# Alignment rows: last column passed on by a TensorE product and a ScalarE copy, rows handed on in three pieces per chunk

**Trace summary.** How to read it: one execution, slowest core, us unless ns; L and a number is a source line. 1 busy time by engine, 2 the same in 40 slices (tenths; PEclk the granted TensorE clock), 3 DMA queues, 4 the chain that set the end, 5 groups by cost and what they waited for, 6 DMA issues and landing times. The chain is left out here.

```text
span 664.6 us, 6763 instructions; the slowest of 8 cores (659.1 to 664.6 us)
## 1 busy us (share of the span) xinstructions
PE 383.4 (58%) x1485; PEld 226.7 (34%) x1486; DVE 486.5 (73%) x1286; ACT 306.7 (46%) x687; POOL 301.4 (45%) x172
## 2 busy tenths in 40 slices
PE   2289899489580438677686778697766220000322
PEld 1157677347340324343433343444332120000111
DVE  4368778448576197988888897979796569995554
ACT  1257767224133558575866858575853220000011
POOL 5303500070041059697897889796989300001000
PEclk9769899859695858988998988887988765555555
DMA  3494000000000262507070606133340000001000
GB/s 84 118 303 130 3 1 2 1 0 1 0 0 2 45 210 54 201 19 237 2 254 0 234 21 194 62 104 153 79 176 0 1 8 2 0 6 14 1 0 8
DMA packets 23899, 45.40 MB, mean 68 GB/s; under 512 B 7354, under 2 KB 13619, under 8 KB 23731
## 3 DMA queue, kind: packets, MB, share of 16 engines
q1 hardware_dynamic: 23219, 44.82, 21.8%
q10 hardware_dynamic: 640, 0.16, 0.2%
HBM read 42.49 MB, written 0.39 MB: 65 GB/s over the span
## 5 line engine op out<-in xcount | busy, mean ns | idle before, releaser
L1510 POOL TENSOR_TENSOR m_read<-m_state,m_c_rep 128x1024 f32<-128x1024 f32 x64 | 149.1, 2351 | 27.6 <-DVE m_state L1495 27.5
L1426 PE MATMUL bank<-m_read,ident 128*128 128x512 f32 x256 | 135.6, 672 | 29.8 <-POOL m_read L1510 29.8
L1456 ACT ACTIVATE bank<-bank,w_a 128x256 f32<-128x256 f32 x256 | 101.8, 455 | 39.8 <-DVE m_state L1495 39.3
L1475 POOL TENSOR_TENSOR m_inp<-m_u_kept,m_b_rep 128x1024 f32<-128x1024 f32 x40 | 93.5, 2345 | 41.2 <-DMA m_b_rep<-m_rows 30.7
L1495 DVE TENSOR_TENSOR_SCAN m_state<-bank,m_state,m_inp 128x256 f32<-128x256 f32 x128 | 84.7, 729 | 10.1 <-ACT bank L1456 9.1
L1495 DVE TENSOR_TENSOR_SCAN m_state<-bank,m_inp 128x256 f32<-128x256 f32 x128 | 77.5, 670 | 13.6 <-POOL m_read L1510 7.0
L1426 PEld LDWEIGHTS bank<-m_read,ident 128*128 128x128 f32 x256 | 51.6, 212 | 93.5 <-issue 47.2
L448 DVE TENSOR_REDUCE s_top<-bank 128x1 f32<-128x512 f32 x64 | 43.9, 686 | 14.6 <-PE bank L395 13.4
L529 ACT ACTIVATE s_prob<-bank,s_shift 128x512 f32<-128x512 f32 x64 | 43.9, 687 | 22.7 <-DVE s_shift L455 22.6
L2105 PE MATMUL bank<-db_follow,db_below 77*77 77x512 f16 x2 | 1.3, 633 | 78.1 <-DVE db_follow L2048 76.1
L426 PE MATMUL bank<-s_probt,s_vpad 128*128 128x128 f32 x320 | 43.3, 285 | 0.0
(11 more groups left out here) (425 smaller groups left out, 775.6 us busy)
## 6 DMA issues: line engine op xcount, KB each, us to landing
m_b_rep<-m_rows SPq DMA_DIRECT2D x32, 512.0 KB, 9.8
m_c_rep<-m_rows SPq DMA_DIRECT2D x32, 512.0 KB, 9.1
w_taps<-in_mb_conv SPq DMA_DIRECT2D x1, 2048.0 KB
w_in_w<-in_mb_in SPq DMA_DIRECT2D x1, 1024.0 KB
s_k<-kparts SPq DMA_DIRECT2D x6, 128.0 KB
s_q<-qparts SPq DMA_DIRECT2D x6, 128.0 KB
w_out_w<-in_mb_out SPq DMA_DIRECT2D x1, 512.0 KB
w_xp_w<-in_mb_xp SPq DMA_DIRECT2D x1, 384.0 KB
```

The lines of the kernel that those rows point to most:

```text
L1426: done = pe.matmul(self.chip.bank[:, SUM, :], self.chip.ident[:], m.read[:, q % READS, n % PAIR].rearrange("p c t -> p (c t)"), start=(n = ...
L1456: last = a.activation(self.half(DECAY + at % DECAYS, c), m.step[:, c], ACT.Exp, scale=m.w.a[:, k // CHUNKS, c, n:n + 1])
L1475: return eng.tensor_tensor(lanes(m.inp[:, q % INPUTS]), u.unsqueeze(1).broadcast_to([P, PAIR, NCH, CH]), over_channels(m.b_rep, p), ALU.mult)
L1510: g.tensor_tensor(m.read[:, q % READS], lanes(m.state[:, p]), over_channels(m.c_rep, p), ALU.mult)\
```

**Timings so far.**

| | us |
|---|---|
| time, median of 3 runs | 667.92 |
| lowest and highest | 666.39 to 669.74 |
| the profiled execution's own time | 666.45 |
| its span, slowest of 8 cores | 664.6 |
| the other cores' spans | 659.1 to 664.3 |
| first to last scan of the cost rows, starts | 544.7 to 601.2 |
| VectorE busy in the 27 us from 544 to 571 | 25.26 |
| VectorE busy from 602 to 610 | 0.19 |

**Task.**

```python
D = _pairwise_euclidean(small, large)          # 77 x 512
def _dtw_cost(D):
    row0 = jnp.cumsum(D[0])
    def row_step(prev_row, d_row):
        first = d_row[0] + prev_row[0]
        def col_step(left, inp):
            d_ij, up, diag = inp
            r = d_ij + jnp.minimum(jnp.minimum(up, left), diag)
            return (r, r)
        _, rest = lax.scan(col_step, first, (d_row[1:], prev_row[1:], prev_row[:-1]))
        row = jnp.concatenate([first[None], rest])
        return (row, row)
    _, rows = lax.scan(row_step, row0, D[1:])
    return jnp.concatenate([row0[None], rows], axis=0)
...
i_idx, j_idx, valid = _backtrack(R, T_small, T_large)
contrib = small[i_idx] * valid[:, None].astype(small.dtype)
expanded = jnp.zeros((T_large, d), dtype=small.dtype).at[j_idx].add(contrib)
...
x = x + _L1_xattn_ref(ctx_1024, _layernorm(x, axis=-1))
x = x + _L1_ffn_ref(_layernorm(x, axis=-1), L1_ffn_w_gate, L1_ffn_w_up, L1_ffn_w_down)
```

**Change tried.** The shuffle is gone. A product on TensorE with a shifted unit matrix (`next_lane`, made once from `ident`) takes the last column of a row from lane p to lane p + 1 in PSUM, for lane 0 from lane 31, which holds `BIG`. ScalarE copies the result to column 0, two steps ahead. Three PSUM slots are used in turn. The rows of a chunk are handed on in three pieces, of 32, 32 and 13 rows. The sync queue issues 44 of the 48 transfers, and the ScalarE queue the last four of those into `above`, after its last copy.

```diff
--- before.py
+++ after.py
@@ -1782,9 +1782,14 @@
 STEPS = CTX + DELAY * (NC - 1)
 OWN = S // SHARERS
 DPIECES = 4
+SLOTS_OUT = 3
+LAST = 4
 CBLOCKS = S // P
 
 STRIDE = 3
+
+
+PIECES = ((0, 32), (32, 64), (64, CTX))
 BIG = 1e30
 
 
@@ -1859,6 +1864,7 @@
                     out = bank[0:CTX, 1 + n, 0:S // DPIECES]
                     pe.matmul(out, ones[:], sq[:, cols(n)], start=True, stop=False)
                     pe.matmul(out, ct[:], xnt[:, cols(n)], start=False, stop=True).then_inc(s["prod"], 1)
+                costs.tensor(pe)
 
             @block.scalar
             def _(a):
@@ -1920,38 +1926,66 @@
         self.here_cost, self.above = here_cost, above
         sb = lambda n, shape, dt=F32: chip.sb(ctx, "dc_" + n, shape, dt)
         self.least, self.first = sb("least", [NC, 2, CW]), sb("first", [NC, 1])
-        names = ("set", "least", "row", "passed", "stored", "own_set", "own_x")
+        self.next_lane = sb("next_lane", [LANES, NC])
+        names = ("set", "least", "row", "next_lane", "moved", "passed", "stored", "own_set", "own_x")
         self.s = {n: chip.sem("dc_" + n) for n in names}
 
-    def hand_on(self, eng, c, to):
+    def hand_on(self, eng, c, rows, to):
         here_cost, above, cost, s = self.here_cost, self.above, self.cost, self.s
 
-        at = slice(1 + DELAY * c, 1 + DELAY * c + CTX)
         cols = slice(1 + c * CW, 1 + (c + 1) * CW)
+        first, end = rows
+        at = 1 + DELAY * c
+        eng.wait_ge(s["row"], DELAY * c + end)
         if to == "here":
-            eng.dma_start(here_cost[:, cols], cost[c:c + 1, at, 1:]).then_inc(s["stored"], 16)
+            eng.dma_start(here_cost[first:end, cols], cost[c:c + 1, at + first:at + end, 1:]).then_inc(s["stored"], 16)
         else:
-            eng.dma_start(above[1:CTX, cols], cost[c:c + 1, at.start:at.stop - 1, 1:]).then_inc(s["stored"], 16)
+
+            end = min(end, CTX - 1)
+            eng.dma_start(above[1 + first:1 + end, cols], cost[c:c + 1, at + first:at + end, 1:])\
+                .then_inc(s["stored"], 16)
 
     def sync(self, sp):
-        s, hand_on = self.s, self.hand_on
-        for c in range(NC):
-
-            sp.wait_ge(s["row"], DELAY * c + CTX)
-            hand_on(sp, c, "here")
-        sp.wait_ge(s["stored"], 2 * 16 * NC)
+        for c, rows in self.pieces():
+            self.hand_on(sp, c, rows, "here")
+            if (c, rows) not in self.last_pieces():
+                self.hand_on(sp, c, rows, "above")
+        sp.wait_ge(self.s["stored"], 2 * 16 * NC * len(PIECES))
+
+    def tensor(self, pe):
+
+        s, bank = self.s, self.chip.bank
+        pe.wait_ge(s["next_lane"], 2)
+        for at in range(STEPS - DELAY):
+            pe.wait_ge(s["row"], at + 1)
+            if at >= SLOTS_OUT:
+                pe.wait_ge(s["passed"], at - SLOTS_OUT + 1)
+            pe.matmul(bank[0:NC, 5 + at % SLOTS_OUT, 0:1], self.next_lane[:],
+                      self.cost[:, at + 1, CW:CW + 1], start=True, stop=True).then_inc(s["moved"], 1)
 
     def scalar(self, a):
-        s, hand_on = self.s, self.hand_on
-        for c in range(NC):
-            a.wait_ge(s["row"], DELAY * c + CTX)
-            hand_on(a, c, "above")
+
+        s, bank, ident = self.s, self.chip.bank, self.chip.ident
+        a.activation(self.next_lane[:, 0:1], ident[0:LANES, LANES - 1:LANES], ACT.Copy).then_inc(s["next_lane"], 1)
+        a.activation(self.next_lane[:, 1:NC], ident[0:LANES, 0:NC - 1], ACT.Copy).then_inc(s["next_lane"], 1)
+        for at in range(STEPS - DELAY):
+            a.wait_ge(s["moved"], at + 1)
+            a.activation(self.cost[0:NC, at + 1 + DELAY, 0:1], bank[0:NC, 5 + at % SLOTS_OUT, 0:1],
+                         ACT.Copy).then_inc(s["passed"], 1)
+        for c, rows in self.last_pieces():
+            self.hand_on(a, c, rows, "above")
+
+    def last_pieces(self):
+
+        return self.pieces()[-LAST:]
+
+    def pieces(self):
+
+        return sorted(((c, rows) for c in range(NC) for rows in PIECES), key=lambda piece: DELAY * piece[0] + piece[1][1])
 
     def vector(self, v):
         chip, dist, cost, dist_here = self.chip, self.dist, self.cost, self.dist_here
         least, first, s = self.least, self.first, self.s
-
-        shift = [(p - 1) % LANES for p in range(LANES)]
 
         def above_row(at):
             up = cost[0:NC, at, :]
@@ -1975,10 +2009,6 @@
             if at < STEPS - 1:
                 v.wait_ge(s["row"], at + 1)
                 above_row(at + 1)
-            if at < STEPS - DELAY:
-
-                v.stream_shuffle(cost[:, at + 1 + DELAY, 0:1], cost[:, at + 1, CW:CW + 1], shift)\
-                    .then_inc(s["passed"], 1)
 
         own = chip.own[:].rearrange("p t d -> p (t d)")
         halves = chip.x[:].rearrange("p t d -> p (t d)")
```

**Outcome.** Run time went down by 0.65%.

| | before | after |
|---|---|---|
| median, us | 667.75 (20 runs) | 662.63 (20 runs) |
| ratio, with 95% interval | | 0.9935 (0.9918 to 0.9952) |
| the profiled execution's own time, us | 666.45 | 660.27 |
| its span, slowest core, us | 664.6 | 658.5 |
| VectorE busy over the span, us | 486.5 | 485.6 |

The ratio is worth 4.3 us of 667.75, 3.2 to 5.5 by the interval; the difference of the medians, 5.1 us, lies inside it. Some executions of any kernel run in a slower state, some 2% longer, and the ratios here and the medians of the experiments leave them out.

A forecast was written before the change was run, and what follows sets the result against it. The prediction took VectorE's chain of rows to set the time, with the period staying at 0.62 us; the trace back begins 3.8 us earlier, so 667.9 - 3.8 = 664.1 us, with a range of 660.8 to 669.0.

The forecast's parts named there:

- The shuffle costs nothing: In the 91 steps on VectorE, the 0.14 us shuffle lies in the scan's wait for the minimum; removing it saves nothing.
- The chain over TensorE and ScalarE fits into two steps: Scan, product, copy and three hand-overs take about 1.1 us of two steps' 1.24, so the period stays 0.62 us.
- The product: In the chain from lane to lane, one f32 product on TensorE takes about 0.35 to 0.4 us.
- The slower outcome that the prediction named: Product and hand-overs 0.3 us longer, chain 1.4 us, period 0.70: 7 us lost against 3.8 won, 671 us; slower: 0.13.
- The end: After the last scan, only 13 rows per lane are left; the trace back begins near 606.3, 3.8 us earlier.
- The four issues on ScalarE's queue: They start after ScalarE's last copy, at about 600.9, take 0.6 to 0.8 us each and end near 603.7.
- Landing and barrier: Between the last issue and the trace back, an estimated 2.3 to 2.8 us, less than 4.0, because little is queued.
- Why the issues lagged before: At the old kernel's end, 77-row hand-over issues take 1.72 us each in the median and lag; the last starts at 604.4.

**Why the prediction was right, and which of its sizes were off.**

The prediction said that the time would fall by 3.8 us, from 667.9 to 664.1, all of it at the end of the alignment. Measured were 662.63 us and a ratio of 0.9935, which is 4.3 us (3.2 to 5.5). Below, the end is the time from the start of the last scan to the start of the trace back, and an issue is the time for which a queue is taken up with starting one transfer.

**The main cause of the outcome is the rows that leave early.** In the kernel before, all 0.31 MB of cost rows were sent when their chunks were done, in the last steps, and drained at about 20 GB/s; the end took 8.85 us in the mean of the cores. With pieces, only the last 13 of the 77 rows of a chunk are left for the end, and it took 4.85 us. Four kernels show it. With the shuffle put back and the three pieces kept, the end was 4.64 us and the ratio 0.9948. With the product kept and whole chunks it was 8.63 us and the ratio 1.0012. With the product and chunks cut into 64 and 13 rows it was 5.01 us and the ratio 0.9951. With the shuffle and the same cut, but all rows held until their chunk was done, it was 8.08 us and the ratio 1.0001.

**The shuffle costs nothing: right.** The prediction read it from two steps of equal length, one with and one without a shuffle. All of the kernels take 56.5 or 56.6 us from first to last scan. With the shuffle taken out, VectorE is idle for 0.04 us before each scan instead.

**The chain over TensorE and ScalarE fits into two steps: right, and its size was too large.** Scan, product, copy and three hand-overs were put at 1.1 us of 1.24. From the start of the scan to the end of the copy it was 0.79, without the third hand-over, for which the sum had some 0.05. The product was the term that was off most, put at 0.35 to 0.4 us from one with 77 rows of weights, and 0.19 with 32 rows; the copy took 0.16 and not 0.20. The two hand-overs that the trace shows took 0.06 us (scan to product) and 0.04 (product to copy). The slower outcome that the prediction named needed a chain of 1.4 us, some two thirds longer than the measured one.

**The end: the sum was right, and two of its terms were wrong in opposite directions.** The prediction had 5.1 us from the start of the last scan to the trace back (601.19 to 606.3); in the trace shown it is 5.0. It let the issues end 2.5 us after the last scan's start; they ended after 3.3 (599.62 to 602.90). The four issues on ScalarE's queue, put at 0.6 to 0.8 us each, took 3.89 us together, 0.97 each, and the last began 2.2 us after its row was there. It also had no term for the sync queue, which now has 44 of the 48 transfers, began its last one 2.0 us after its row was there and ended only 0.2 us before the other. Landing and barrier, put at 2.3 to 2.8 us, took 1.7. The two errors, 0.8 us more and 0.9 us less, cancelled, and that the end came out so close is luck. How much the lag of the issues was worth shows in a further kernel: with the shuffle put back and all upper-row transfers on ScalarE's queue, the last two issues began at once, the end fell to 3.0 us and the ratio to 0.9916.

**Why the issues lagged before: only partly right.** The prediction took 1.72 us as what an issue of 77 rows costs, and the lag as what set the end. With whole chunks and the product, the same transfers took 0.63 and 0.76 us in the median, and the end was still 8.63 us. With the 64 and 13 rows held back, the last issue was over 3.7 us before the trace back began, and the data flowed on in between. In these kernels the data still to be moved set the end, and shorter issues hardly shortened it; the issues came to count only once few rows were left, as in the changed kernel. The forecast came out all the same, since it counted the 13-row issues by the shortest ones.

The other explanation is the number of DMA engines that a transfer is spread over, read from the packet counts: 4 for the 76 rows of an upper-row transfer before, 16 and 12 in the changed kernel. With 77 instead of 76 rows, and so 11 instead of 4, the end was 8.41 us and the ratio 0.9989 (0.9963 to 1.0014). With 16, 13 and 12, but no row sent early, it was the 8.08 us above. So the spread, with the cut itself, is worth 0.8 us of the 4.0 at most. What limits the flow to about 20 GB/s stays open.

**What to carry to other kernels.**

When a stage must be handed on in full before the next can start, look at what is still to be moved when its last instruction ends, and at the rate of that moving; let all that is ready leave earlier, and keep the last piece small. A busy instruction can be free: compare two steps with and without it before giving it to other engines. Share the last transfers between the queues so that none lags. ScalarE's copies were the reason to give its queue only the last four transfers here; with the shuffle back and no copies, giving it all 24 upper-row transfers and not those four alone took the end from 4.64 to 2.99 us. Whether it could have taken more of them beside its copies was not tried.

**What the runs showed of the hardware that was not expected.**

- The issue of a 77-row transfer from one partition lengthened as transfers piled up: on the sync queue from 0.80 us for the first to 1.88 for the last but one, on ScalarE's from 1.20 for the first and 0.61 for the shortest to 1.86 for the last. In the median it was 1.72 and 1.31 us there, and 0.76 and 0.63 us where the sync queue had nearly finished before ScalarE's began. The length of an issue in the trace is thus no fixed cost of its transfer.
- Rows of 256 bytes from one partition to many flowed at about 20 GB/s, short bursts aside, with 4 and 11, 11 and 11, or 16, 13 and 12 DMA engines to a transfer alike (the engines read from the packet counts).
- An f32 product with 32 rows of weights, 8 columns and one moving column took 0.19 us at a granted clock of 0.50 (1.2 GHz), and the copy of its result by ScalarE 0.16.
- After the last issue of 13 rows ended, the trace back began 1.7 to 1.9 us later; counted from the start of that issue it was 2.5 us (602.15 to 604.62) in the changed kernel and 2.6 (603.48 to 606.11) with the shuffle back and all upper-row transfers on ScalarE's queue. The Trainium skill (DMA: Bandwidth & Descriptors, Anatomy of one DMA — SWDGE (gpsimd) path) puts the fixed cost of a transfer, setup and completion together, at about 2.0 us, for transfers issued from GpSimd. Those here are issued from other queues, and the 2.5 to 2.6 us have the barrier in them, so they are of that size but do not test it.
